# A decoder layer in one kernel: the second norm moved into the attention rounds, and the retention heads interleaved

## The chip, the cores and the metric

The kernel runs on one core of one Trainium2 chip. The metric is the device time of one execution in microseconds (us), taken as the median of several runs. Engines are named as in the profile: PE (TensorE matmul, with PEld for its weight loads), DVE (VectorE), ACT (ScalarE), POOL (GpSimd) and SP (SyncE, which issues nearly all DMAs). Semaphore waits order the engines; each engine and each DMA queue works through its own list in order.

## The reference

`x` is 8 batches of 256 tokens by 512 features, 2048 tokens in all. Three sublayers follow one another, each on a layer norm of `x`, each added to `x`:

```python
x = x + attn(layernorm(x))                 # 16 heads of 128, q and k with rms norm, softmax
x = x + retention(layernorm(x), ctx, ctx)  # 4 heads of 128
x = x + experts(layernorm(x))              # 16 experts, top 4, and a shared one
```

The change lies in the second sublayer and at the end of the first. For each of the 4 retention heads, with `xh` and `kh` the head's 128 features of the normed `x` and of `ctx`:

```python
Q = xh @ Wh; K = kh @ Wh; V = kh @ Wh      # the same head weight
scores = Q @ K.T / sqrt(128)               # per batch, 256 x 256
A = maximum(abs((scores * decay).sum(over the 8 batches)), 1.0)
O = A @ V                                  # one A for all batches of the head
Y = (O - mean(O)) / sqrt(var(O) + eps) * gamma + beta   # over all 512 features
out = (relu(x @ gate_w) * Y) @ out_w       # x: the normed input of the sublayer
```

## The kernel before

Every matmul of the reference is three matmuls on the chip: `matmul3` (L80, L81, L82) multiplies high by low, low by high and high by high halves of operands that were split into a high part (written by ACT) and a low part (DVE subtracts the high part from the whole).

**Attention** (`attention`, L120) runs 32 rounds, 4 groups of 4 heads by 8 batches; `rounds()` gives the order and every engine has its own `body(i, b, g)`. A round does the scores of round i, the projections of round j = i + 1 (6 of 12 matmuls each, from the tile `xt`), the flips of the probabilities, `weigh` (probabilities times values) for four heads and the output projection. `xt` holds one batch of the normed and transposed `x`, as high and low halves, and has one buffer: SP loads it from the DRAM tensor `xt_scratch` (L277) once PE has finished the projections of the batch before. In the rounds of the first group the first norm is done on the side: DVE normalises a token tile, PE transposes it (L426), ACT writes the high half (`turned_high`), DVE the low half (L710) into the one buffer `turned`, and SP stores it to `xt_scratch` (`keep`, L295, two DMAs of 512 KB a batch). The last group (rounds 24 to 31) finishes `x` batch by batch and takes the statistics for the second norm (L794).

**Retention** (`retention`, L903) is a block "heads" and a block "mix", with a barrier between them. "heads" does the second norm of all 16 token tiles at its start (transposes L1013, high halves L1114, low halves L1178) into `xT`, which stays in SBUF. Then the 4 heads follow one another: `head(0, True)` and a loop over heads 1 to 3. Within a head, keys, queries and values are projected quarter by quarter (512 tokens each), interleaved with the scores; then a chain on DVE (times `decay`, negate and clip, maximum) and ACT and DVE again (high and low half of A, L1261) leads to the output, 24 matmuls, which ACT reads out (L1159). DVE takes the statistics of O (`head_stats`, L1196) one head later. SP's `load_head` (L979 to L991) loads the head's weight, its decay mask and its four quarters of `ctx`. At the end SP loads `gate_w` into `w_raw`.

```python
keys(0); keys(1); ln_flips()   # first head only
queries(0); values(0); keys(2); queries(1); values(1); scores(0)
keys(3); queries(2); values(2); scores(1)
queries(3); values(3); scores(2); scores(3)
output()
```

"mix" (L1283 on) splits the gate weights (ACT L1481, DVE L1534), loads the first tiles of `xT` (SP L1360) and `out_w` (L1366, after the gate weights are split, since both use `w_raw`), does the group norm, and then goes through the 16 tiles: gate, gate times Y (L1568), flip, output projection, third norm, router. After it come the experts, which the change does not touch.

Of the kernel before, what the change touches and what calls it, by code (L numbers as in the profile page):

```python
# [15 lines left out]
P = 128  # L16
B, S, E = 8, 256, 512
N = B * S
# [101 lines left out]
def attention(nc, x, stats, mean, rstd, xt, w, w_raw, ident, neg_half, x_dram, xt_dram, wqkv, wo, q_scale, k_scale,  # L120
# [10 lines left out]
    READY = 3  # L131
    with Space(nc, "attn") as s:
# [90 lines left out]
        def rounds(eng, first, body, between=None):  # L223
# [38 lines left out]
        def _(sp):  # L262
# [29 lines left out]
            def keep(b):  # L292
                for tile in range(2):
                    sp.wait_ge(turned_lo, 2 * b + (tile - 3))
# [3 lines left out]
                sp.wait_ge(turned_kept, 16 * (2 * b - 2))  # L298
# [21 lines left out]
            with sp.Fori(1, B - 3) as b:  # L320
                load_x(b + 3)
                due = sp.to_reg(6 * b + 6)
                keep(b + 1)
                load_xt(b + 1, b + 1, due)
                clear(b)
            with sp.Fori(B - 3, B - 1) as b:
                due = sp.to_reg(6 * b + 6)
                keep(b + 1)
# [18 lines left out]
            with sp.Fori(0, B - 1) as b:  # L347
                load_xt(b + ((G - 1) * B + 1), b + 1)
# [3 lines left out]
        def _(pe):  # L352
# [67 lines left out]
            def turn(i, tile):  # L420

                pe.wait_ge(xn_ready, 2 * i + (tile + 1))
# [20 lines left out]
            def body(i, b, g, more=True, refill=None, last=False, ln=None):  # L443
                j = i + 1
                new = g if refill == "v" else None
# [6 lines left out]
                if ln is not None:  # L452
                    turn(i, 0)
# [9 lines left out]
                if ln is not None:  # L463
                    turn(i, 1)
# [9 lines left out]
                if ln is not None:  # L474
                    pe.wait_ge(turned_lo, 2 * i + 2)
# [28 lines left out]
        def _(act):  # L504
# [54 lines left out]
            def turned_high(i, tile):  # L559
                act.wait_ge(xn_turned, 2 * i + (tile + 1))  # L560
                if tile > 0 or not isinstance(i, int) or i > 0:
                    act.wait_ge(turned_kept, 32 * i + 16 * tile)
# [3 lines left out]
            def body(i, b, g, more=True, refill=None, last=False, ln=None):  # L566
                j = i + 1
                exponentials(i, 0)
# [7 lines left out]
                if ln is not None:  # L576
                    turned_high(i, 0)
# [61 lines left out]
        def _(dve):  # L639
# [58 lines left out]
            def normalise_x(i, tile):  # L698

                t = 2 * i + (tile + 4)  # L700
                if tile == 0 and (not isinstance(i, int) or i > 0):
                    dve.wait_ge(rstd_ready, i)
                    dve.wait_ge(xn_turned, 2 * i)
# [4 lines left out]
            def turned_low(i, tile):  # L708
                dve.wait_ge(turned_hi, 2 * i + (tile + 1))
# [14 lines left out]

            def body(i, b, g, more=True, refill=None, last=False, ln=None):
                j = i + 1
                maxima(i, 0)
# [7 lines left out]
                if ln is not None:  # L735
                    normalise_x(i, 0)
# [3 lines left out]
                if ln is not None:  # L740
                    turned_low(i, 0)
# [7 lines left out]
                if ln == "all":  # L749
                    stats_of(i, 0)  # L750
                invert_sums(i, 2)
# [3 lines left out]
                if ln is not None:  # L755
                    normalise_x(i, 1)
# [6 lines left out]
                if ln == "all":  # L763
                    stats_of(i, 1)
                oT_low(i, 1)
# [3 lines left out]
                if ln is not None:  # L769
                    turned_low(i, 1)  # L770
                pT_low(i, 2)
                oT_low(i, 2)
                split_some(g, refill, 6)
                if ln == "all":
# [90 lines left out]
        def _(pool):  # L865
# [10 lines left out]
            def inverse_std(i):  # L876
                pool.wait_ge(var_ready, i + 1)
                nc.gpsimd.tensor_tensor(rstd[:, bass.ds(2 * i + 6, 2)], var[:, :], neg_half[:, 0:2],
                                        ALU.pow).then_inc(rstd_ready, 1)

            def body(i, b, g, more=True, refill=None, last=False, ln=None):
                for u in range(HG):
                    if more:
                        inverse_rms(i + 1, u)
                    normalise(i, u)
                if ln == "all":
# [1647 lines left out]
```

## Time and profile before

| What | Value |
|---|---|
| Median of 3 runs | 2324.42 us (2323.6 to 2325.28) |
| Profiled execution, its own time | 2324.74 us |
| Its span in the profile | 2322.8 us |
| PE busy | 2182.8 us, 94% of the span |
| PEld, DVE, ACT, POOL busy | 1924.7, 1397.3, 984.7, 460.4 us |
| Mean granted clock of PE | 0.975 of full speed |
| DMA, moved in all | 341.72 MB, mean 147 GB/s |

The profiled execution lies 0.3 us above the median of the runs, and its span leaves out 1.9 us around it. The span falls into attention (to 1098 us), the heads of the retention (1098 to 1228.5), the mix (from 1228.5) and the experts. Near 1100 us, in slices 19 and 20 of the page's 40, PE's busy share is lowest and the granted clock dips: that is the second norm at the start of "heads".

### The profile page before, as it was taken

Reading aid. Unit: us, or ns where it says so; the run is one execution under the profiler, and the core shown is the slowest. Engines: PE = TensorE matmul, PEld = TensorE weight load, DVE = VectorE, ACT = ScalarE, POOL = GpSimd, SP = SyncE. Lnnn points to the kernel's source line nnn. Section 1 sums busy time; section 2 is a strip of 40 time slices with the busy share of each in tenths; the row PEclk is TensorE's granted clock in tenths of the full one; section 3 lists DMA queues with packets and bytes.
Section 4 is the critical chain, followed back from the end, with each engine's and each line's share of the span. In section 5 each row is a group of like instructions: output and inputs, shape, how many; then the busy total and the mean of one; then the engine's idle time right before and its main releaser. Section 6 shows DMA issues by size and latency. Waiting matters only on the chain. (4 is left out here: it accounts for less than half of the span.)

```text
span 2322.8 us, 38540 instructions
## 1 busy us (share of the span) xinstructions
PE 2182.8 (94%) x13202; PEld 1924.7 (83%) x13202; DVE 1397.3 (60%) x2514; ACT 984.7 (42%) x2062; POOL 460.4 (20%) x451
## 2 busy tenths in 40 slices
PE   6999999999999999997787979999999999999987
PEld 4888888888888888886566759999999999999986
DVE  5666665556555666654776735425666666665555
ACT  3444444445444444443442221215666666664110
POOL 1222232222222232222004400720000000000333
PEclk9999999999999999998798989999999999999998
DMA  6323322222222300110114542855888888887566
GB/s 225 100 101 104 105 91 73 72 72 99 84 72 72 101 33 29 36 36 10 38 47 122 160 150 87 320 193 186 269 287 274 272 281 274 277 265 266 180 216 207
DMA packets 165440, 341.72 MB, mean 147 GB/s; under 512 B 9472, under 2 KB 97152, under 8 KB 155520
## 3 DMA queue, kind: packets, MB, share of 16 engines
q1 hardware_dynamic: 155136, 307.33, 40.4%
q0 software_dynamic: 10240, 33.56, 4.2%
q8 instruction: 37, 0.61, 0.1%
q14 instruction: 27, 0.22, 0.0%
HBM read 248.58 MB, written 83.89 MB: 143 GB/s over the span
## 5 line engine op out<-in xcount | busy, mean ns | idle before, releaser
L80 PE MATMUL attn_bank<-weights_w,weights_xt 128*128 128x512 f32 x768 | 308.9, 402 | 13.5 <-DVE attn_qk L656 5.0
L81 PE MATMUL attn_bank<-weights_w,weights_xt 128*128 128x512 f32 x768 | 303.6, 395 | 0.0
L82 PE MATMUL attn_bank<-weights_w,weights_xt 128*128 128x512 f32 x768 | 303.0, 395 | 0.0
L868 POOL TENSOR_TENSOR attn_rms<-attn_sums,all_neg_half 128x4 f32<-128x4 f32 x128 | 132.5, 1035 | 746.0 <-DVE attn_sums L652 746.0
L545 ACT ACTIVATE attn_probs<-attn_bank,attn_neg_max 128x256 f32<-128x256 f32 x256 | 119.1, 470 | 298.6 <-DVE attn_neg_max L675 298.6
L80 PE MATMUL moe_gate<-moe_hT,moe_g_w 128*128 (+1 forms) x736 | 208.1, 283 | 10.1 <-DVE moe_g_w L2212 10.1
L80 PE MATMUL moe_up<-moe_hT,moe_u_w 128*128 (+1 forms) x736 | 210.3, 286 | 0.0
L82 PE MATMUL moe_gate<-moe_hT,moe_g_w 128*128 (+1 forms) x736 | 208.4, 283 | 0.0
L81 PE MATMUL moe_gate<-moe_hT,moe_g_w 128*128 (+1 forms) x736 | 208.3, 283 | 0.0
L82 PE MATMUL moe_up<-moe_hT,moe_u_w 128*128 (+1 forms) x736 | 207.7, 282 | 0.0
L81 PE MATMUL moe_up<-moe_hT,moe_u_w 128*128 (+1 forms) x736 | 207.6, 282 | 0.0
L2030 POOL DMA_INDIRECT moe_got<-slot_out,moe_slot x64 | 68.0, 1063 | 704.1 <-DMA slot_out<-moe_y 610.7
L652 DVE TENSOR_REDUCE attn_sums<-attn_squares 128x4 f32<-128x516 f32 x128 | 88.4, 691 | 189.8 <-ACT attn_squares L525 189.4
L80 PE MATMUL moe_down<-moe_d_w,moe_act_w 128*128 128x512 f32 (+1 forms) x416 | 166.3, 400 | 16.4 <-DVE moe_act_w L2247 15.6
L80 PEld LDWEIGHTS attn_bank<-weights_w,weights_xt 128*128 128x128 f32 x768 | 146.3, 190 | 41.6 <-issue 6.7
L82 PEld LDWEIGHTS attn_bank<-weights_w,weights_xt 128*128 128x128 f32 x768 | 145.9, 190 | 31.7
L81 PEld LDWEIGHTS attn_bank<-weights_w,weights_xt 128*128 128x128 f32 x768 | 146.2, 190 | 23.8
L81 PE MATMUL moe_down<-moe_d_w,moe_act_w 128*128 128x512 f32 (+1 forms) x416 | 165.0, 397 | 0.0
L82 PE MATMUL moe_down<-moe_d_w,moe_act_w 128*128 128x512 f32 (+1 forms) x416 | 163.7, 393 | 0.0
L80 PEld LDWEIGHTS moe_gate<-moe_hT,moe_g_w 128*128 128x128 f32 x736 | 137.6, 187 | 13.0 <-DMA moe_hT<-xt_scratch 10.2
L2161 ACT ACTIVATE moe_act_w<-moe_act_full 128x512 fp32r<-128x512 f32 x120 | 57.1, 520 | 196.7 <-PE moe_down L82 193.5
L872 POOL TENSOR_TENSOR attn_probs<-attn_probs,attn_inv_sum 128x512 f32<-128x512 f32 x128 | 135.5, 1059 | 22.8 <-DVE attn_inv_sum L680 22.8
(327 smaller groups left out, 5710.5 us busy)
## 6 DMA issues: line engine op xcount, KB each, us to landing
moe_d_raw<-in_w_down SPq DMA_DIRECT2D x48, 768.0 KB, 5.7
moe_g_raw<-in_w_gate SPq DMA_DIRECT2D x48, 704.0 KB, 5.1
moe_u_raw<-in_w_up SPq DMA_DIRECT2D x48, 704.0 KB, 4.8
moe_hT<-xt_scratch SPq DMA_DIRECT2D x32, 1024.0 KB, 5.7
weights_xt<-xt_scratch SPq DMA_DIRECT2D x31, 1024.0 KB, 6.4
slot_rows<-attn_zeros SPq DMA_DIRECT2D x24, 1024.0 KB, 8.6
moe_x_rows<-slot_rows SPq DMA_DIRECT2D x32, 512.0 KB, 5.5
slot_out<-moe_y SPq DMA_DIRECT2D x32, 512.0 KB, 6.2
```

Source lines behind the costliest of these rows:

```text
L80: nc.tensor.matmul(out, a_hi, b_lo, start=start, stop=False)
L81: nc.tensor.matmul(out, a_lo, b_hi, start=False, stop=False)
L82: return nc.tensor.matmul(out, a_hi, b_hi, start=False, stop=stop)
L545: last = nc.scalar.activation(probs[:, u % 2, tile, :], score_bank[u % 2][:, tile * S:(tile + 1) * S], ACT.Exp, bias=neg_max[:, u, tile:ti ...
L652: nc.vector.reduce_sum(sums[:, n, :], squares[:, n % 2, :, :], AX_X).then_inc(summed, 1)
L868: nc.gpsimd.tensor_tensor(rms[:, n, :], sums[:, n, :], neg_half[:, 0:HG], ALU.pow).then_inc(rms_ready, 1)
L872: nc.gpsimd.tensor_tensor(probs[:, u % 2, :, :], probs[:, u % 2, :, :], inv_sum[:, u, :].unsqueeze(2).to_broadcast([P, 2, S]), ALU.mult).t ...
L2030: nc.gpsimd.indirect_dma_start(out=got[:, t % 2, k, :], out_offset=None, in_=slot_out, in_offset=bass.IndirectOffsetOnAxis(ap=slot[:, t, k ...
L2161: last = nc.scalar.activation(act_w[k, HI, it, :], act_full[k, it, :], ACT.Copy)
```

## The change

It has three parts.

1. **Second norm in the attention rounds.** In the last group the rounds 25 to 31 now also normalise the batch that the round before finished (batch b − 1 in round b). DVE adds the moments (`second_moments`, 7 small operations), two normalise and two low-half operations; PE two turns of 4 transposes; ACT two high halves; POOL one `inverse_std`; SP two stores of 512 KB to `xt_scratch` (`keep`), which for five of the rounds stand ahead of the next `xt` load on SP. Only batch 7, two tiles, is normed at the start of "heads".
2. **Heads interleaved.** The loop over heads is written out as `first()`, `both(h)` three times and `last(3)`. `both(h)` puts the keys and queries of head h + 1 between the scores of head h and its output, and the values of h + 1 after the output. The normed `x` of batches 0 to 6 is loaded from `xt_scratch` head by head (`load_turned`, two DMAs of 917,504 bytes a head in runs of 1 KB). The high half of `ctx` is written by ACT, the low half by POOL. The keys' high and low halves lie in `gw`, the quarters of `ctx` in `xs`.
3. **Gate weights in the last head.** `gate_w`, its split and the first two tiles for "mix" are done in `last(3)`; "mix" loses them, and its load of `out_w` no longer waits.

```diff
@@ rounds: last group @@
-                body(b + (G - 1) * B, b, G - 1, last=True)
-            body(G * B - 1, B - 1, G - 1, more=False, last=True)
+                body(b + (G - 1) * B, b, G - 1, last=True, ln="second")
+            body(G * B - 1, B - 1, G - 1, more=False, last=True, ln="second")
@@ SP, last group @@
-            with sp.Fori(0, B - 1) as b:
-                load_xt(b + ((G - 1) * B + 1), b + 1)
+            load_xt((G - 1) * B + 1, 1)
+            load_xt((G - 1) * B + 2, 2)
+            with sp.Fori(0, B - 3) as b:
+                due = sp.to_reg(6 * b + 6 * ((G - 1) * B + 3))
+                keep(b, b + FIRST_TURNS)
+                load_xt(b + ((G - 1) * B + 3), b + 3, due)
+            for b in (B - 3, B - 2):
+                keep(b, b + FIRST_TURNS)
@@ PE, round @@
+                    turn(i, k, 0 if ln == "second" else 1)
                 weigh(i, 1)
                 flip_probs(i, 2)
                 if more:
                     project(j, 4, new)
+                if ln == "second":
+                    turn(i, k, 1)
                 weigh(i, 2)
@@ ACT, round @@
                 if ln is not None:
-                    turned_high(i, 1)
+                    turned_high(k, 0 if ln == "second" else 1)
                 pT_high(i, 2)
                 oT_high(i, 2)
+                if ln == "second":
+                    turned_high(k, 1)
                 pT_high(i, 3)
@@ heads, SP @@
+                load_hw(0)
+                load_ctx(0, 0)
+                load_ctx(0, 1)
+                load_turned(0, first_in)
+                load_ctx(0, 2)
+                load_ctx(0, 3)
+                load_decay(0)
+                load_turned(1, second_in)
+                for h in range(2, RH):
+                    load_turned(h, rest_in)
+                for h in range(1, RH):
+                    sp.wait_ge(hw_ready, h)
+                    load_hw(h)
+                    for n in range(NB):
+                        load_ctx(h, n)
+                    sp.wait_ge(decayed, 2 * h)
+                    load_decay(h)
+                sp.wait_ge(v_flipped, NB * RH)
                 sp.dma_start(w_raw[:, :, :], gate_w...)
@@ heads, PE @@
+                def both(h):
+                    new = h + 1
+                    scores(h, 0)
+                    keys(new, 0)
+                    scores(h, 1)
+                    queries(new, 0)
+                    scores(h, 2)
+                    keys(new, 1)
+                    scores(h, 3)
+                    queries(new, 1)
+                    keys(new, 2)
+                    queries(new, 2)
+                    keys(new, 3)
+                    queries(new, 3)
+                    output(h, True)
+                    for n in range(NB):
+                        values(new, n)
@@ heads, ACT, first() @@
+                    for n in (2, 3):
+                        keys_whole(0, n)
+                        keys_high(0, n)
+                        ctx_high(1, n - 2)
+                    for n in range(NB):
+                        queries_high(0, n)
+                    for n in range(NB):
+                        values_high(0, n)
@@ heads, last(3) on ACT; DVE writes the low halves the same way @@
+                    for c in range(EC):
+                        nc.scalar.activation(gw[:, HI, c, :], w_raw[:, c, :], ACT.Copy).then_inc(gw_hi, 1)
@@ mix, SP @@
-                tile_in(0, 0)
-                tile_in(1, 1)
-                sp.wait_ge(w_ready, EC)
                 sp.dma_start(w_raw[:, :, :], out_w.rearrange("(c p) n -> p c n", p=P)).then_inc(w_loaded, 16)
```

How the instructions stand, on ACT in a round of the last attention group. Before (`attn_oT` is the high half of a head's result, `attn_pT` of its probabilities):

```order
L557 ACTIVATE attn_oT<-attn_bank 128x256 [waits attn_o_done]
L552 ACTIVATE attn_pT<-attn_bank 128x512 [waits attn_p_flipped]
L557 ACTIVATE attn_oT<-attn_bank 128x256 [waits attn_o_done]
L552 ACTIVATE attn_pT<-attn_bank 128x512 [waits attn_p_flipped]
L557 ACTIVATE attn_oT<-attn_bank 128x256 [waits attn_o_done]
```

Now, in the same place:

```order
L572 ACTIVATE attn_oT<-attn_bank 128x256 [waits attn_o_done]
L575 ISA
L577 REGISTER_ALU [waits attn_xn_turned]
L578 ACTIVATE attn_turned<-attn_bank 128x512 [waits attn_turned_kept]
L567 ACTIVATE attn_pT<-attn_bank 128x512 [waits attn_p_flipped]
L572 ACTIVATE attn_oT<-attn_bank 128x256 [waits attn_o_done]
L575 REGISTER_ALU
L577 REGISTER_ALU [waits attn_xn_turned]
L578 ACTIVATE attn_turned<-attn_bank 128x512 [waits attn_turned_kept]
L567 ACTIVATE attn_pT<-attn_bank 128x512 [waits attn_p_flipped]
L572 ACTIVATE attn_oT<-attn_bank 128x256 [waits attn_o_done]
```

The two high halves of the norm stand ahead of the probabilities of the third and the fourth head, and each waits for `turned_kept`, the landing of the store before it.

On SP at the start of "heads", before (`ret_w_raw` takes the quarters of `ctx`):

```order
L984 DMA heads_hw_raw<-in_head_w 128x128
L986 DMA heads_decay<-in_decayT 128x512
L991 DMA ret_w_raw<-in_ctxT 128x512 x2
L991 DMA ret_w_raw<-in_ctxT 128x512 [waits heads_ctx_ready] x2
```

Now (`all_rows` takes the quarters of `ctx`, `second_xT` the normed `x`):

```order
L1043 DMA heads_hw_raw<-in_head_w 128x128
L1049 DMA all_rows<-in_ctxT 128x4x128 x2
L1039 DMA second_xT<-xt_scratch 128x7x256 x2
L1049 DMA all_rows<-in_ctxT 128x4x128 [waits heads_ctx_ready] x2
L1053 DMA heads_decay<-in_decayT 128x512
L1039 DMA second_xT<-xt_scratch 128x7x256 x6
L1043 DMA heads_hw_raw<-in_head_w 128x128 [waits heads_hw_ready]
L1049 DMA all_rows<-in_ctxT 128x4x128 [waits heads_ctx_ready] x4
L1053 DMA heads_decay<-in_decayT 128x512 [waits heads_decayed]
```

All eight loads of the normed `x`, for all four heads, stand ahead of the weight and the first quarter of `ctx` of head 1.

On ACT in the same stretch, before, from the end of the norm on (`heads_qT` is the queries' high half, `heads_v` the values', `heads_kT` the keys'):

```order
L1130 ACTIVATE heads_qT<-heads_bank 128x512 [waits heads_q_done]
L1135 ACTIVATE heads_v<-heads_bank 128x2x256 [waits heads_v_flipped]
L1123 ACTIVATE ret_w_raw<-heads_bank 128x512 [waits heads_v_flipped,heads_k_done]
L1125 ACTIVATE heads_kT<-heads_bank 128x512
L1130 ACTIVATE heads_qT<-heads_bank 128x512 [waits heads_q_done]
```

Now, from the end of the norm of batch 7 on (`ret_w_raw` and `ret_gw` are the keys, `ret_xs` the high half of a quarter of `ctx`):

```order
L1225 ACTIVATE ret_w_raw<-heads_bank 128x512 [waits heads_k_done]
L1219 ACTIVATE ret_gw<-heads_bank 128x512 [waits heads_k_done]
L1231 ACTIVATE ret_xs<-all_rows 128x512 [waits heads_k_done,heads_ctx_loaded0]
L1225 ACTIVATE ret_w_raw<-heads_bank 128x512 [waits heads_k_done]
L1219 ACTIVATE ret_gw<-heads_bank 128x512 [waits heads_k_done]
L1231 ACTIVATE ret_xs<-all_rows 128x512 [waits heads_k_done,heads_ctx_loaded1]
L1238 ACTIVATE heads_qT<-heads_bank 128x512 [waits heads_q_done] x4
L1244 ACTIVATE heads_v<-heads_bank 128x2x256 [waits heads_v_flipped] x4
```

The first two quarters of head 1's `ctx` (the two L1231 rows) stand ahead of all queries and values of head 0.

## Rows read from the trace of the kernel before

**Rows 1.** Busy time by stretch: us, each engine's busy (x), PEclk, DMA share, GB/s.
```profile
145.05:178.97 33.92, 32.53 (x186) 27.86 (x186) 21.93 (x49) 14.68 (x40) 8.76 (x9) 1.00 0.34 108
932.20:964.10 31.90, 31.66 (x178) 27.02 (x177) 18.82 (x38) 13.94 (x38) 8.06 (x8) 1.00 0.10 33
1098.20:1131.00 32.80, 19.01 (x70) 12.97 (x70) 21.92 (x46) 11.62 (x20) 2.90 (x1) 0.57 0.13 43
1177.90:1201.80 23.90, 19.28 (x112) 16.32 (x112) 18.22 (x47) 11.49 (x22) 0.00 (x0) 1.00 0.17 58
```

**Rows 2.** First group's norm: timeline (start, us, engine, line, what) and DMA issues.
```profile
135.47 0.60 PE L426 MATMUL attn_bank<-all_ident,attn_xn 128*128 128x128 f32 x4
139.43 0.68 DVE L710 TENSOR_TENSOR attn_turned<-attn_bank,attn_turned 128x512 fp32r<-128x512 f32 x1
xt_scratch<-attn_turned SPq DMA_DIRECT2D x2, 512.0 KB, 3.5
```

**Rows 3.** Last group: timeline of a round's end and the next round's start, load's landing.
```profile
958.42 0.69 DVE L656 TENSOR_TENSOR attn_qk<-attn_bank,attn_rms 128x512 f32<-128x512 f32 x1 [0.73 <-POOL attn_rms L868]
963.75 0.28 PE L80 MATMUL attn_bank<-attn_pT,attn_v 128*128 128x256 f32 x1
972.44 0.39 PE L80 MATMUL attn_bank<-weights_w,weights_xt 128*128 128x512 f32 x1
...
DMA to landing us min/median/max: 4.7/4.7/4.7
```

**Rows 4.** Kernel's start: a small load on SP's queue, its issue and its landing.
```profile
4.54 0.47 SPq L306 DMA_DIRECT2D attn_scale_in<-in_q_scale  x1
attn_scale_in<-in_q_scale SPq DMA_DIRECT2D x1, 0.5 KB, 9.4
```

**Rows 5.** Busy DMA engines in the experts' and attention's stretches, columns as Rows 1.
```profile
967.00:968.00 1.00, 1.00 (x6) 0.83 (x5) 1.00 (x4) 1.00 (x4) 0.00 (x0) 1.00 1.08 459
1281.00:1282.00 1.00, 1.00 (x6) 0.82 (x5) 0.00 (x0) 0.03 (x1) 0.00 (x0) 1.00 0.99 289
1365.00:1366.00 1.00, 1.00 (x6) 0.47 (x5) 0.00 (x0) 0.00 (x0) 0.00 (x0) 1.00 1.02 335
```

**Rows 6.** Start of "heads": first load and its landing, first queries, last values.
```profile
1100.06 0.34 SPq L984 DMA_DIRECT2D heads_hw_raw<-in_head_w  x1
heads_hw_raw<-in_head_w SPq DMA_DIRECT2D x1, 64.0 KB, 1.8
1131.03 0.80 PE L80 MATMUL heads_bank<-second_xT,heads_hw 128*128 128x512 f32 x1 [1.50 <-DVE second_xT L1178]
1143.61 0.68 DVE L1221 TENSOR_TENSOR heads_v<-heads_bank,heads_v 128x512 fp32r<-128x512 f32 x1
```

**Rows 7.** One head on PE: last value flip, first and last late score, output's first and last.
```profile
1189.92 0.60 PE L1042 MATMUL heads_bank<-all_ident,ret_w_raw 128*128 128x128 f32 x4
1190.27 0.36 PE L80 MATMUL heads_bank<-heads_qT,heads_kT 128*128 128x256 f32 x1
1193.10 0.28 PE L82 MATMUL heads_bank<-heads_qT,heads_kT 128*128 128x256 f32 x1
1196.00 0.50 PE L80 MATMUL heads_bank<-heads_v,heads_a 128*128 128x512 f32 x1 [2.62 <-DVE heads_a L1261]
1201.35 0.39 PE L82 MATMUL heads_bank<-heads_v,heads_a 128*128 128x512 f32 x1
```

**Rows 8.** Start of "mix": gate split, `out_w` split, first gate times Y, `out_w`'s landing.
```profile
1228.54 0.63 ACT L1481 ACTIVATE mix_gw<-ret_w_raw 128x512 fp32r<-128x512 f32 x1 [2.18 <-PEq L59]
1240.15 2.20 ACT L1481 ACTIVATE mix_ow<-ret_w_raw 128x512 fp32r<-128x512 f32 x4 [9.43 <-DMA ret_w_raw<-in_out_w]
1245.24 0.68 DVE L1568 SCALAR_TENSOR_TENSOR mix_wy<-mix_gate,mix_y 128x512 f32<-128x512 f32 x1
ret_w_raw<-in_out_w SPq DMA_DIRECT2D x1, 1024.0 KB, 8.4
```

More of the change, by code:

```diff
@@ L131, in attention @@
     READY = 3
+    FIRST_TURNS = B - 2
+    FIRST_STATS = B - 3
     with Space(nc, "attn") as s:
@@ L451, in body @@
                     project(j, 1, new)
-                if ln is not None:
-                    turn(i, 0)
+                if ln in ("all", "turn"):
+                    turn(i, k, 0)
                 flip_probs(i, 0)
@@ L575, in body @@
                 split_some(g, refill, 1)
-                if ln is not None:
-                    turned_high(i, 0)
+                if ln in ("all", "turn"):
+                    turned_high(k, 0)
                 pT_high(i, 0)
@@ L739, in body @@
                 invert_sums(i, 1)
-                if ln is not None:
-                    turned_low(i, 0)
+                if ln in ("all", "turn"):
+                    turned_low(k, 0)
                 pT_low(i, 0)
@@ new lines, in values @@
+                def values(h, n):
+                    pe.wait_ge(k_full_ready, NB * h + (n + 1))
+                    if n >= 2:
+                        pe.wait_ge(v_ready, NB * h + (n - 1))
+                    else:
+                        pe.wait_ge(q_ready, NB * h + (n + 3))
+                    for q in range(4):
+                        last = nc.tensor.transpose(v_bank[n % 2][:, q * P:(q + 1) * P],
+                                                   k_full[:, n, q * P:(q + 1) * P], ident[:, :])
+                    last.then_inc(v_flipped, 1)
@@ L1095, in head, with first, last @@
                             last.then_inc(o_done, 1)
-                head(0, True)
-                with pe.Fori(1, RH) as h:
-                    head(h, False)
+                def first():
+                    keys(0, 0)
+                    keys(0, 1)
+                    ln_flips()
+                    keys(0, 2)
+                    keys(0, 3)
+                    pe.wait_ge(ln_ready, 2)
+                    pe.wait_ge(first_in, 32)
+                    for n in range(NB):
+                        queries(0, n)
+                    for n in range(NB):
+                        values(0, n)
+                    pe.wait_ge(second_in, 32)
+                def both(h):
[15 more added lines that the diff above has]
+                        values(new, n)
+                    if isinstance(h, int):
+                        pe.wait_ge(rest_in, 32 * (RH - 2))
+                def last(h):
+                    for n in range(NB):
+                        scores(h, n)
+                    output(h, False)
+                overlapped(pe, first, both, last)
             def v_view(part, n):
@@ L1166, in _, with last @@
+                def last(h):
+                    a_high(h, 0)
+                    a_high(h, 1)
+                    act.wait_ge(gate_w_loaded, 16)
+                    act.wait_ge(scored, NB * RH)
+                    for c in range(EC):
+                        nc.scalar.activation(gw[:, HI, c, :], w_raw[:, c, :], ACT.Copy).then_inc(gw_hi, 1)
+                    for n in range(4):
+                        read_output(h, n)
+                overlapped(act, first, both, last)
             @block.vector
```

600 lines of the change are left out of this document (325 added, 275 removed).

## The prediction

> **What bounds the kernel now.** I first read the busy shares of the page (PE 94%), then the busy time by stretch, to see where PE is not the bound, and last the timeline of the places that the change touches. The stretches fall into three kinds. A round of the last attention group is bound by PE: 31.66 us busy of 31.90 [rows 1]. Each instruction put on PE there lengthens the round by its own time, and other engines have room as long as they deliver in time. In the heads PE is idle for a fifth: 19.28 us of 23.90 in one head, and 19.01 of 32.80 at the start of "heads", where the granted clock is 0.57, much of the stretch at the lower of the two levels, 1.2 GHz [rows 1]. There PE waits for the chain of the norm, so here the change looks for its gain. At the start of "mix" PE waits for weights: ACT idles 9.43 us for `out_w` [rows 8].
>
> **Part 1, the norm in the attention rounds (costs).** Seven rounds get the work that the rounds of the first group have. On PE a turn costs 0.35 us (four transposes from 135.47 to the next matmul at 135.82; the row's 0.60 holds the pipeline's tail) [rows 2], 0.7 for two. The wait counts for more. ACT's `turned_high` of the second tile waits for the landing of the first tile's store, since `turned` has one buffer, and behind it on ACT stand the probabilities of head 3, for which PE's last `weigh` waits. The chain, in the times of a round of before: DVE's last `scale_rows` starts at 958.42 and is through by 959.1 [rows 3]; the low half of tile 0 takes 0.6 of 0.68 [rows 2], to 959.7; the store is issued at 959.9 and lands 3.5 later [rows 2], at 963.4; ACT then writes the high half of tile 1 (0.6) and of the probabilities (0.5), to 964.65; DVE the two low halves, to 965.5. PE starts head 3's `weigh` at about 965.65 in place of 963.75 [rows 3]: +1.9 a round, the two turns hidden in it. Six rounds: +11.4; the last round has the same chain, its times at the lower clock, +2.1. **Sum +13.5.** Bounds: 0.7 a round, if the wait were free (+5), and 2.5 (+17), if the second store holds the next load too. That load: the second store issues at 965.2 and lands at 968.7, the load lands 4.7 later [rows 3] with 0.2 for its issue, at 973.6; the next round needs it at 972.44 [rows 3] plus 1.9, that is 974.3. It has 0.7 to spare. DVE's moments and POOL's `inverse_std` cost nothing: DVE has 13 us free in a round, POOL 24 [rows 1].
>
> **Part 2, the start of the heads (gains little).** Of the norm, 14 of 16 tiles go: from about 1108.5 to 1131.03 [rows 6], 22.5 us. But what takes its place is the queue. SP's queue is served in order: at the kernel's start a load of 0.5 KB behind others takes 9.4 us to land [rows 4]. Ahead of the first quarter of `ctx` of head 1 now stand 0.07 MB of weight, four quarters of `ctx` and the mask (1.31 MB), eight loads of the normed `x` (7.34 MB) and the next weight; with itself 9.04 MB. The loads of `x` come in runs of 1 KB from DRAM. Where such runs fill the queue they move 335 GB/s; runs of 512 B move 289, runs of 8 KB 459 [rows 5]. I take 330 for the 7.34 MB (22.2 us) and 289 to 330 for the rest, 512 B runs in the main (5.5 us): 27.7 us. The first load is issued at 1100.06 and its 64 KB land 1.8 later [rows 6], so data flow from 1101.2, and head 1's first quarter lands at **1129**, where before the first queries began at 1131.03. It matters for head 0 because ACT works in order and `ctx_high(1, 0)` stands ahead of the last keys and of all queries and values of head 0. From that landing to the first `both` I count 11.7 us: before, four quarters of queries and values with two of keys and three of scores took from 1131.03 to 1144.3, 13.3 us [rows 6]; the 36 score matmuls leave, at 0.12 each (24 of them from 1190.27 to 1193.10 [rows 7]) 4.3 us, but two banks in place of four make queries and values wait for their low halves, of which I take back 2.7. Bounds: 9 and 13.3. `both(0)` starts at 1140.7.
>
> By the Trainium skill, page "DMA: Bandwidth & Descriptors", section "Specifications", a transfer of at least 512 B reaches line rate, 435 GB/s; the 9.04 MB would take 20.8 us and the sum would be 7 us lower. The rows speak against it here: 1 KB runs at 335 lie well below the 459 of long ones [rows 5].
>
> **Part 2, the heads themselves (gains).** A head of before takes 23.90 us [rows 1]. A `both` has the same work on PE: 48 score matmuls at 0.12 (5.8 us), 24 projections and 24 of the output at 0.233 each (from 1196.00 to 1201.35 are 23 steps [rows 7]; 11.2), four value flips at 0.35 (1189.92 to 1190.27 [rows 7]; 1.4): 18.4. What goes is the wait of 2.62 for the decay chain ahead of the output [rows 7], which four projections now cover (12 matmuls, 2.8 us). What stays is a wait for low halves and for reads at the turns from queries to output and to values, 2.5 us. **20.9 a head**, three are 62.7, plus 1.0 as `both(0)` starts at a low clock after the idle stretch: 63.7. Bounds: 18.4, PE without a gap, and 23.9, no gain. ACT's longer list (four `ctx_high` a head, 2.4 us, and each waits some 4 us for a load that follows `ctx_ready`) costs nothing as long as it stays under PE: it has 12 us free in a head [rows 1]. The last head, scores 5.8, chain 2.6, output 5.6, reads and statistics up to the barrier 2.9 (its last output matmul to 1228.50, as before) and 0.8 for DVE's four gate splits ahead of the statistics: 17.7. The block ends at 1140.7 + 63.7 + 17.7 = 1222.1 in place of 1228.5: **−6.4**.
>
> **Part 3, the start of "mix" (gains).** Before, the gate split starts at 1228.54, `out_w` lands 8.4 after its issue, at 1240.1, and gate times Y starts at 1245.24, 16.7 us into the block [rows 8]. `out_w` now goes out at 0.9 into the block and not at 3.2, with less ahead of it in the queue: it lands at 7.8 in place of 11.6. **−3.8** (bounds −2.3, the earlier issue alone, and −6, if gate times Y then waits for nothing else).
>
> **Sum:** +13.5 − 6.4 − 3.8 = +3.3 on the profiled execution's 2324.74, 2328.0; its median lies 0.3 lower, so **2327.7 us**, 0.14% slower. A measurement of this kernel tells a change from none at about 0.2%, 4.6 us: "same" is 2319.8 to 2329.1.
>
> **The rivals.**
> - *The queue does not hold head 0 back* (the two loads of head 1 get through among the others, or ACT's queries do not wait for them). For it: nothing of before has so deep a queue in front of a small load with work waiting. Against: rows 4. Then `both(0)` starts after the queries of head 0, some 12.6 us earlier: 2315.1. Faster.
> - *A faster queue*, at the 459 GB/s of the long runs: 9.04 MB take 19.7 us, 8 less: 2319.7. Against: each row of shorter runs. By the Trainium skill's page "DMA: Bandwidth & Descriptors", section "Specifications", it would be nearly so.
> - *The rounds pay for the turns alone*, 0.7 each, because the store lands before ACT gets there or PE has slack at head 3: 13.5 becomes 5: 2319.2. Faster. For it: a round of the first group, which has the norm and more, is only 2.02 longer than one of the last [rows 1]. Against: there the tiles stand a half round apart, here one head.
> - *A slower queue* (ends slower): the 1 KB runs, taken with a stride from seven places, move 250 GB/s. 7.34 MB take 29.4 us in place of 22.2: +7.2, 2334.9. It decides from about 310 GB/s down, where the sum passes +0.2%. For it: 289 for the shortest runs [rows 5].
> - *The interleaving brings nothing*: the waits for low halves, for ACT and for `ctx` take what the chain gave back, a head stays at 23.9 and the change does not do what it says: 3 × 3.0 = +9, 2336.7. Against: PE has 18.4 us of work and no other engine over 19.
>
> **How the numbers follow.** My forecast has 0.55, its own range 2323 to 2332.5 (the bounds of the wait in the rounds and of the first head, taken together); most of that is "same" (0.37), the upper end "slower" (0.17), a hundredth faster. The queue that does not hold has 0.08, the fast queue 0.05, the cheap rounds 0.10: faster 0.24 in all with that hundredth. The slow queue has 0.15, no gain in the heads 0.07: slower 0.39. The range of 8 in 10 runs from 2315 to 2336: it takes in the faster rivals and the slow queue and leaves out the last rival and the far bounds.
>
> **What would show it.** Right, if a round of the last group takes 33.8 us, with ACT idle before the high half of tile 1 until a DMA of `xt_scratch` lands; if ACT idles near 1113 to 1129 at the high half of `ctx` of head 1, until that load lands, with PE idle too and its granted clock at the low level; if a `both` takes about 20.9 us; if gate times Y comes some 13 us into "mix". Wrong, if queries of head 0 run before 1120 (the first rival), if a round takes 32.6 (the third), if the queue is still busy with `x` at 1134 (the fourth), or if a `both` shows PE waiting over 4 us (the fifth).

## The result and the profile after

| | Before | After |
|---|---|---|
| Median, first set | 2325.26 us (6 runs, 2323.6 to 2326.09) | 2336.19 us (6 runs, 2330.22 to 2340.75) |
| Ratio, first set | | 1.0049, 95% interval 1.0039 to 1.006 |
| Median, second set | 2324.72 us (15 runs, 2322.11 to 2331.96) | 2332.38 us (5 runs, 2329.95 to 2334.62) |
| Ratio, second set | | 1.0035, 95% interval 1.0022 to 1.0049 |
| Profiled execution; span | 2324.74; 2322.8 us | 2335.9; 2334.1 us |
| PE busy; mean granted clock | 2182.8 us; 0.975 | 2181.6 us; 0.975 |

The change makes the kernel slower, by 0.49% in the first set of runs and 0.35% in the second. PE's busy time is the same; it waits longer. The forecast of 2327.7 us had the sign and the two waits that cost most, but was 8.5 us short of the first median, which lies just above the end of its range (2336).

Busy time by stretch of the kernel after: a round of the last attention group that waits for its load, a usual one, the start of "heads" up to the first `both`, and the three `both` (columns as in [rows 1]):

```profile
914.00:948.58 34.58, 33.08 (x185) 28.11 (x186) 21.61 (x50) 14.92 (x40) 9.26 (x9) 1.00 0.17 61
948.58:982.45 33.87, 32.75 (x185) 27.82 (x184) 21.68 (x51) 14.80 (x40) 9.26 (x9) 1.00 0.18 62
1117.58:1158.06 40.48, 14.12 (x48) 9.93 (x49) 10.04 (x19) 12.60 (x23) 7.83 (x7) 0.62 0.80 243
1158.06:1179.08 21.02, 19.13 (x115) 16.28 (x114) 11.92 (x22) 13.03 (x26) 5.18 (x4) 1.00 0.23 66
1179.08:1200.98 21.90, 19.38 (x115) 16.21 (x114) 14.82 (x38) 13.31 (x27) 5.18 (x4) 1.00 0.23 64
1200.98:1221.70 20.72, 19.10 (x115) 16.28 (x114) 13.41 (x36) 12.62 (x25) 2.59 (x2) 1.00 0.04 14
```

Against [rows 1], a round went from 31.90 to 33.87 and a head from 23.90 to 21.2. The start of "heads" is a stretch of waiting: PE is busy for 14 of 40 us at a mean clock of 0.62, while the DMA engines, at 0.13 before, are now busy for 0.80 of it.

Timeline of the kernel after, ACT, PE and the landing behind them, in a round and at the start of "heads" and of "mix" (start, us, engine, line, what; in brackets the idle time before and what ended it):

```profile
914.41 0.49 PE L80 MATMUL attn_bank<-weights_w,weights_xt 128*128 128x512 f32 x1 [0.54 <-DMA weights_xt<-xt_scratch]
...
971.49 0.60 ACT L578 ACTIVATE attn_turned<-attn_bank 128x512 fp32r<-128x512 f32 x1 [1.63 <-DMA xt_scratch<-attn_turned]
973.46 0.39 PE L80 MATMUL attn_bank<-attn_pT,attn_v 128*128 128x256 f32 x1 [0.86 <-DVE attn_pT L702]
...
1117.58 0.34 SPq L1043 DMA_DIRECT2D heads_hw_raw<-in_head_w  x1
1147.73 0.63 ACT L1231 ACTIVATE ret_xs<-all_rows 128x512 fp32r<-128x512 f32 x1 [13.64 <-DMA all_rows<-in_ctxT]
1151.11 0.79 PE L80 MATMUL heads_bank<-second_xT,heads_hw 128*128 128x512 f32 x1 [15.23 <-DVE heads_qT L1347]
...
1240.39 0.35 SPq L1514 DMA_DIRECT2D mix_gamma_b<-in_gamma  x1
1248.14 2.19 ACT L1639 ACTIVATE mix_ow<-ret_w_raw 128x512 fp32r<-128x512 f32 x4 [9.90 <-DMA ret_w_raw<-in_out_w]
1253.87 0.68 DVE L1721 SCALAR_TENSOR_TENSOR mix_wy<-mix_gate,mix_y 128x512 f32<-128x512 f32 x1
```

The reader sees both forecast waits by name. In a round, ACT waits 1.63 us for a store to `xt_scratch` before it may write the second tile's high half, and 0.86 of that comes through to PE at head 3's `weigh`. At the start of "heads", ACT waits 13.64 us for the first quarter of `ctx` of head 1, and PE waits 15.23 us for the low halves of head 0's queries, which stand behind it.

The DMA view of the kernel after, from 1118 to 1148, in 40 slices:

```profile
GB/s 40 130 221 128 180 309 299 360 385 374 358 347 327 293 309 348 359 350 348 347 348 350 350 348 347 348 347 350 350 347 348 350 345 350 348 348 335 307 283 101
second_xT<-xt_scratch SPq DMA_DIRECT2D x8, 896.0 KB, 9.9
```

The normed `x` in its runs of 1 KB moves at a level 348 GB/s. The first slices, in which head 0's weight and two quarters of `ctx` move in runs of 512 B, are slower, at 40 to 221 GB/s. What slows them isn't shown: SP does wait for `ctx_ready`, but only from 1120.1 on, when it has issued all of these and 1.8 MB of `x` behind them.

**Where the time went.** I compare four executions by the start of the same instruction, DVE's addition to `x`, at the ends of stretches. Each column is worked out as the stretch's length less that in the first profile of before; "again" are second profiles of both kernels, from the experiments. The marks at the ends of the last group and of the next stretch, first before, then after:

```profile
874.29 0.68 DVE L696 TENSOR_TENSOR all_x<-attn_bank,all_x 128x512 f32<-128x512 f32 x1
1096.29 0.69 DVE L696 TENSOR_TENSOR all_x<-attn_bank,all_x 128x512 f32<-128x512 f32 x1 [2.06 <-PE attn_bank L82]
1254.23 0.69 DVE L1579 TENSOR_TENSOR all_x<-mix_out,all_x 128x512 f32<-128x512 f32 x1 [1.32 <-PE mix_out L82]
```
```profile
877.38 0.68 DVE L714 TENSOR_TENSOR all_x<-attn_bank,all_x 128x512 f32<-128x512 f32 x1
1113.81 0.69 DVE L714 TENSOR_TENSOR all_x<-attn_bank,all_x 128x512 f32<-128x512 f32 x1 [2.06 <-PE attn_bank L82]
1264.05 0.69 DVE L1732 TENSOR_TENSOR all_x<-mix_out,all_x 128x512 f32<-128x512 f32 x1 [1.31 <-PE mix_out L82]
```

| Stretch (times of before) | Before again | After | After again |
|---|---|---|---|
| start to round 21 (to 773.74), unchanged | +0.1 | +1.6 | −1.0 |
| rounds 22, 23 (to 874.29), unchanged | +1.6 | +1.5 | +1.6 |
| last group (to 1096.29), norm in the rounds | −1.9 | **+14.4** | **+14.2** |
| heads and mix up to its first addition (to 1254.23) | −0.1 | **−7.7** | **−7.4** |
| rest of mix, to the experts' first addition (1402.12) | 0.0 | +0.9 | +0.8 |
| rest of the experts, unchanged | −0.4 | +0.6 | −2.6 |
| span | −0.7 | +11.3 | +5.6 |

The two rows that the change was costed in give +6.7 and +6.8. The rest, +4.6 and −1.2, lies where no cost was forecast, most of it in code that the change leaves alone. Most of it differs from execution to execution as much as between the kernels; whether that holds for rounds 22 and 23 stays open (see the last experiments).

### The profile page after: what moved, and what is told of

Same layout as the page of the kernel before. It is cut to its first block and busy times, and to the rows that moved or that the text cites. A ratio compares the mean times of both kernels' runs of the same rounds, so it can differ in the third digit from the quotient of the medians.

```text
span 2334.1 us, 38491 instructions
## 1 busy us (share of the span) xinstructions
PE 2181.6 (93%) x13202; PEld 1922.6 (82%) x13202; DVE 1386.4 (59%) x2531; ACT 990.6 (42%) x2078; POOL 486.8 (21%) x474
```

## The experiments

"Below the changed kernel" is reckoned from its first median, 2336.19 us. Its second, 2332.38, is 3.8 lower, so such a difference can be off by that much; a table at the end sets each run beside the kernel before of its own set and beside the stretches of the traces.

**The norm left out of the rounds** (`ln="second"` and the stores of the last group removed).

```diff
-                body(b + (G - 1) * B, b, G - 1, last=True, ln="second")
+                body(b + (G - 1) * B, b, G - 1, last=True)
-                keep(b, b + FIRST_TURNS)
                 load_xt(b + ((G - 1) * B + 3), b + 3, due)
```

> The changed kernel with the second norm left out of the attention rounds (no moments, normalise, turns, stores of batches 0 to 6; retention then loads the first norm's values of these batches, so that part of the computation is left out). My theory: the norm in the rounds costs 14.4 us (sum of the seven rounds in the trace of the changed kernel against before), so 2336.2 - 14.4 = 2321.8 us, rounds of the last group back to 31.9 us. Rival (the extra time lies in the granted clock or in the heads and not in the rounds): less than 7 us lower, 2329 or more.

Measured: 2317.11 us (5 runs), 0.9962 of before (0.9948 to 0.9975), 19.1 below the changed kernel, 15.3 below its second median. Busy time of a round of this kernel:

```profile
932.30:964.20 31.90, 31.67 (x178) 26.99 (x177) 18.79 (x39) 13.95 (x38) 8.07 (x8) 1.00 0.09 33
```

The round is back at 31.90, so the rounds carry the loss. By the trace the last group is 16.3 us shorter than in the changed kernel. That is 1.9 more than the 14.4, because the last round ran with less time at the low clock than in the first profile of before (a mean of 0.82 against 0.71 from 1068 to 1097), as it did in the second one (0.82, the table's −1.9).

**Head 1's weight and first two quarters ahead of the normed `x` of heads 1 to 3.**

```diff
                 load_decay(0)
+                sp.wait_ge(hw_ready, 1)
+                load_hw(1)
+                load_ctx(1, 0)
+                load_ctx(1, 1)
                 load_turned(1, second_in)
```

> The changed kernel with the weight and the first two quarters of ctx of head 1 loaded ahead of the normed x of heads 1 to 3. My theory (the queue's order holds head 0 back): the first quarter of head 1 lands some 16 us after the first load's issue in place of 30.1, the first both starts some 28 us after it in place of 40.5, and the time falls by 12, to 2324 us. Rival (it is the amount: the normed x has to be in before the heads can run at all): the wait moves to the normed x of heads 1 to 3, and the time falls by no more than 4, to 2332.

Measured: 2323.88 us (12 runs), 0.999 of before (0.9979 to 1.0), 12.3 below the changed kernel. Timeline of this kernel, the block's first load, ACT's work on that quarter, PE's first score of the first `both`:

```profile
1116.73 0.35 SPq L1043 DMA_DIRECT2D heads_hw_raw<-in_head_w  x1
1135.54 0.63 ACT L1236 ACTIVATE ret_xs<-all_rows 128x512 fp32r<-128x512 f32 x1 [0.61 <-DMA all_rows<-in_ctxT]
1143.12 0.36 PE L80 MATMUL heads_bank<-heads_qT,ret_gw 128*128 128x256 f32 x1
```

The first `both` starts 26.4 us into the block, not 40.5; ACT waits 0.61 us for the quarter, not 13.64. The order of the queue is the cause. Not all of the 14.1 is kept: the later quarters of head 1 still stand behind the normed `x`, PE waits for one of them, and this `both` takes 26.0 us (to 1169.15), not 21.0. By the trace, heads and mix up to the first addition are 9.4 us shorter than in the changed kernel.

```profile
1155.57 0.47 PE L80 MATMUL heads_bank<-ret_xs,heads_hw 128*128 128x512 f32 x1 [3.69 <-POOL ret_xs L1442]
```

**ACT's and DVE's work for head 1 behind head 0's queries and values.** The loads stay as they are; DVE's `split_head_w(1)` moves behind `values_low` likewise.

```diff
                         keys_high(0, n)
-                        ctx_high(1, n - 2)
...
                         values_high(0, n)
+                    ctx_high(1, 0)
+                    ctx_high(1, 1)
```

> The changed kernel with ACT's high halves of the first two quarters of ctx of head 1, and DVE's split of head 1's weight, behind the queries and values of head 0; loads as they are. My theory (the late load matters because ACT works in order): head 0's queries run at once, the first both starts some 31 us after the first load's issue, when that quarter lands, in place of 40.5, and the time falls by 9, to 2327 us. Rival (it is the amount or the order of the loads alone): the first both still starts at 40, 2336 us.

Measured: 2324.79 us (11 runs), 0.9991 of before (0.9981 to 1.0001), 11.4 below the changed kernel. Timeline, the same first load and score, and PE's first keys of head 1:

```profile
1118.31 0.35 SPq L1043 DMA_DIRECT2D heads_hw_raw<-in_head_w  x1
1143.38 0.36 PE L80 MATMUL heads_bank<-heads_qT,ret_gw 128*128 128x256 f32 x1
1150.56 0.76 PE L80 MATMUL heads_bank<-ret_xs,heads_hw 128*128 128x512 f32 x1 [5.51 <-POOL ret_xs L1438]
```

The first `both` starts 25.1 us into the block, sooner than the 31 I expected, as its first scores need no `ctx` of head 1. Then PE waits 5.51 us for that `ctx`, which lands as late as ever, and this `both` takes 29.9 us. So the loss needs both: a late load, and unrelated work queued behind it on ACT. By the trace this fix takes 8.5 us back, the other one 9.4.

**Two buffers for the turned tile** (`turned` gets a leading index `tile`; both tiles wait for the stores of the batch before alone).

```diff
-                if tile > 0 or not isinstance(k, int) or k > 0:
-                    act.wait_ge(turned_kept, 32 * k + 16 * tile)
-                nc.scalar.activation(turned[:, HI, :, :], ...
+                if not isinstance(k, int) or k > 0:
+                    act.wait_ge(turned_kept, 32 * k)
+                nc.scalar.activation(turned[:, tile, HI, :, :], ...
```

> The changed kernel with two buffers for the turned tile, so that the high half of tile 1 does not wait for the store of tile 0. My theory (the wait for the store's landing costs 1.2 of the 2.0 us a round): rounds of 32.6 in place of 33.9, seven of them 9 us, 2327 us. Rival (the room is lost elsewhere: PE's turns and DVE's and ACT's longer lists, or the next load behind the stores): rounds stay at 33.5 or more, at most 3 us lower, 2333.

Measured: 2324.87 us (12 runs), 0.9997 of before (0.9983 to 1.001), 11.3 below the changed kernel. Busy time of a round of this kernel:

```profile
951.00:983.90 32.90, 32.64 (x186) 27.97 (x185) 21.75 (x50) 14.72 (x40) 9.34 (x10) 1.00 0.19 64
```

The round takes about 32.8 (its additions to `x` come 0.9 us later a round than before, where those of the changed kernel come 2.0 later), PE is busy again for all but 0.26 us of the 32.90. The turns, with what they add on the other engines, cost 0.9 a round, the wait for the store's landing 1.1. The last group is 9.6 us shorter than in the changed kernel, 6.7 of it in the six full rounds and 3.0 in the last one, whose length also differs from execution to execution.

**Part 3 undone** (the gate weights split in "mix", `out_w` behind them).

```diff
-                    for c in range(EC):
-                        nc.scalar.activation(gw[:, HI, c, :], w_raw[:, c, :], ACT.Copy).then_inc(gw_hi, 1)
@@ mix, SP @@
+                sp.wait_ge(w_ready, EC)
                 sp.dma_start(w_raw[:, :, :], out_w...
```

> The changed kernel with part 3 undone: the gate weights split at the start of mix, and the load of out_w behind that split, as before. My theory: the last head gets 0.8 us shorter, mix's start 3.3 us longer (gate times Y 16.7 us into the block in place of 13.5), 2338.7 us. Rival (gate times Y waits for the group norm or for the first tiles and not for out_w): no change, 2336 us.

Measured: 2335.82 us (6 runs), 1.0036 of before (1.0022 to 1.005): no different from the changed kernel. In the trace gate times Y comes 16.2 us into the block, 2.7 later than with part 3, but the first addition to `x` in "mix" only 1.6 later: in the changed kernel that piece ran slower. Busy time from gate times Y to that addition, after (the kernel before took 8.99 us at a mean clock of 0.81):

```profile
1253.87:1264.05 10.18, 9.44 (x33) 7.68 (x34) 5.26 (x10) 1.20 (x2) 6.88 (x6) 0.67 0.18 50
```

So the earlier start was partly given back to a lower granted clock (0.67), in the second profile of the changed kernel too (10.14 us at 0.67). Part 3 alone does not bring that on: the six other experiments that keep it and the new retention took 8.67 to 9.42 us there, at 0.73 to 0.80. What does stays open. In the times of the runs the gain of part 3 doesn't show.

**The interleaving undone**: in `both`, scores and output of head h, then keys, queries and values of h + 1, on PE, ACT and DVE alike.

```diff
-                    scores(h, 0)
-                    keys(new, 0)
...
+                    for n in range(NB):
+                        scores(h, n)
+                    output(h, False)
+                    for n in range(NB):
+                        keys(new, n)
+                        queries(new, n)
```

> The changed kernel with the heads' interleaving undone: in each both, scores and output of head h first, then keys, queries and values of head h + 1, on PE, ACT and DVE alike; loads as in the changed kernel. My theory (the interleaving gives 3 us a head): a head back to 24 us in place of 21.2, 2345 us. Rival (the gain of the heads comes from the prefetch and the split of ctx on ACT and POOL): a head stays within 1 us of 21.2, at most 2339 us.

Measured: 2361.18 us (5 runs), 1.0153 of before (1.0138 to 1.0169): 25 above the changed kernel, three times what I expected. Busy time of its three heads:

```profile
1158.42:1187.34 28.92, 20.70 (x116) 16.53 (x114) 11.58 (x23) 13.76 (x26) 5.09 (x4) 0.98 0.16 48
1187.34:1220.34 33.00, 25.24 (x114) 20.07 (x113) 14.49 (x39) 13.67 (x26) 5.10 (x4) 0.81 0.14 42
1220.34:1250.63 30.29, 23.01 (x114) 18.67 (x113) 13.80 (x37) 12.65 (x24) 2.56 (x2) 0.89 0.04 9
```

A head takes 29 to 33 us, well over the 23.90 of before, so this is not the old order: there a head's keys, values and scores overlapped each other, here keys, queries and values run in a row, with PE waiting for `ctx` and low halves between them, and two of the heads with a lowered clock. What PE waited for longest in three heads (us in total, times, longest), of the kernel before, of the changed one and of this one:

```profile
PE heads_bank L80 <- DVE heads_a L1261: 7.9, 3, 2.6
PE heads_bank L80 <- DVE heads_ctx L1206: 3.4, 3, 1.2
```
```profile
PE heads_bank L1123 <- DVE heads_v L1352: 4.0, 3, 1.5
PE heads_bank L80 <- DVE heads_qT L1347: 1.5, 3, 0.5
```
```profile
PE heads_bank L80 <- DVE heads_a L1354: 8.5, 3, 2.8
PE heads_bank L1123 <- DVE heads_qT L1330: 6.1, 5, 1.4
PE heads_bank L80 <- POOL ret_xs L1415: 4.4, 6, 1.1
```

The wait for A behind the decay chain is gone in the changed kernel and back in this one: that is what the interleaving hides. How much it gives over the old order this run doesn't show. A head gained 2.7 by the windows (23.90 to a mean of 21.2), with the new loads and the new split of `ctx` in it.

**All fixes together**: two buffers, the next `xt` load not behind the landing of the stores, head 1's first loads early, ACT's and DVE's work for head 1 late.

```diff
-                keep(b, b + FIRST_TURNS)
+                keep(b, b + FIRST_TURNS, False)
                 load_xt(b + ((G - 1) * B + 3), b + 3, due)
```

> The changed kernel with all fixes: two buffers for the turned tile, the next load of a round not behind the landing of the stores, head 1's weight and first two quarters of ctx ahead of the normed x of heads 1 to 3, and ACT's and DVE's work for head 1 behind head 0's queries and values. My theory: the fixes of the rounds (-11) and of the start of the heads (-12) add up, with 1 to 2 more as PE then has both head 0's queries and head 1's keys at hand: 2312 us, below both kernels. Rival (they share their gain, for example as the queue's amount becomes the wait): 2318 or more.

Measured: 2313.7 us (6 runs), 0.9948 of before (0.9931 to 0.9965), 22.5 below the changed kernel: the fixes of the rounds and of the heads add up, and the result beats both kernels, the one before by 12.9. The timeline of its start of "heads":

```profile
1107.27 0.34 SPq L1044 DMA_DIRECT2D heads_hw_raw<-in_head_w  x1
1133.17 0.36 PE L80 MATMUL heads_bank<-heads_qT,ret_gw 128*128 128x256 f32 x1
1137.33 0.79 PE L80 MATMUL heads_bank<-ret_xs,heads_hw 128*128 128x512 f32 x1 [2.49 <-DVE heads_hw L1387]
```

The first `both` starts 25.9 us into the block, no sooner than with either fix of the heads alone; the two fixes of the heads share their gain, and the 1 to 2 us that I expected on top did not come. PE waits 2.49 for head 1's weight, which DVE now splits last.

**The norm in the rounds alone, with the retention of before** (which norms all tiles itself again), in two runs:

> The attention of the changed kernel with the retention of the kernel before, which norms all tiles again itself (the norm in the rounds is then done for nothing). My theory: rounds +14.4 us and nothing else, 2340 us. Rival (about 3 us more come from code that the change leaves alone, as in the trace of the changed kernel, where round 22 has a stretch at the low clock and is 1.6 longer): 2343 us, with that stretch in round 22 if it comes with the attention's program, without it if it comes with the retention's.

> The attention of the changed kernel with the retention of before, once more: in its first profile the last gathers of the experts took 8 us longer than in any other. My theory (scatter): the tail back to 92 us, the rounds again +14, the median still some 15 to 20 over before. Rival (it belongs to this program): the tail again some 8 longer.

Measured: 2347.86 us, 1.0088 (1.0074 to 1.0102), and 2346.35 us, 1.0097 (1.0081 to 1.0112). By the trace the last group is 13.7 and 14.5 longer than in the first profile of before, as in the changed kernel. In the first of the two the experts took 8.3 longer than before, in the second 0.1 less: that was scatter. The medians are 21 us up, 7 more than the rounds show; what the rest is stays open, so these runs bear out the 14 of the rounds by their traces alone. Neither has the low clock in round 22.

**Both kernels once more**, to see the scatter:

> The kernel before, unchanged, to see how far the stretches that the change leaves alone scatter between two executions. My theory (some 5 us of the changed kernel's 11 are scatter of unchanged code: the clock at the start, a stretch at the low clock in round 22, the last gathers of the experts): these stretches differ from the first profile by 1 to 3 us each, and round 22 may show the low clock. Rival (they belong to the changed program): start, round 22 and tail as in the first profile within 0.5 us.

> The changed kernel, unchanged, for the same reason. My theory: the seven rounds again +14 to +15 us against before, heads and mix again -7 to -8 (their causes are fixed), the rest different by 1 to 3 us from the first profile; median 2331 to 2337 us. Rival (the rest belongs to the changed program): all stretches as in the first profile within 0.5 us, round 22 with the low clock.

Measured: before 2325.49 us, 1.0002 of itself (0.9992 to 1.0013); after 2332.38, as in the table above. Busy time of the same 6 us in round 22, first of the first profile of before, then of its second one, then of the second one of after:

```profile
797.00:803.00 6.00, 5.70 (x37) 5.13 (x38) 2.93 (x6) 2.69 (x6) 0.00 (x0) 1.00 0.31 85
```
```profile
797.00:803.00 6.00, 5.63 (x23) 4.67 (x24) 2.63 (x5) 1.91 (x4) 0.00 (x0) 0.72 0.28 85
```
```profile
797.00:803.00 6.00, 6.00 (x29) 5.11 (x28) 2.32 (x4) 2.14 (x5) 0.00 (x0) 0.72 0.46 167
```

In all three PE has just idled for 1.89 us, waiting for DVE. In the first the granted clock stays at the upper level, in the others it drops to the lower one, 1.2 GHz, for part of the stretch. The kernel before can show it too, so it does not need the change. But all nine profiles with the changed retention have it, and of the four with the retention of before one does. Whether the change makes it likelier, and so whether the 1.6 us in round 22 are in part its cost, stays open.

**All runs side by side**, in us. The stretches are reckoned as in the table above, the medians less that of the kernel before in the same set:

| Run | Last group | Heads and mix to its first addition | Median |
|---|---|---|---|
| changed kernel, first and second time | +14.4, +14.2 | −7.7, −7.4 | +10.9, +7.7 |
| no norm in the rounds | −1.9 | −7.0 | −8.5 |
| head 1's loads first | +14.8 | −17.1 | −1.7 |
| ACT's and DVE's work later | +14.5 | −16.2 | −0.8 |
| two buffers | +4.8 | −6.9 | −0.7 |
| part 3 undone | +14.2 | −6.2 | +9.2 |
| interleaving undone | +14.2 | +18.3 | +34.6 |
| all fixes | +5.1 | −17.7 | −12.9 |
| norm in the rounds alone, first and second time | +13.7, +14.5 | +0.2, +0.6 | +21.3, +21.6 |

Each edit moves the stretch that it touches and leaves the other within about 1 us.

## Why the prediction missed

**Right in sign and in its two waits, short in size.** Both waits that the forecast put a price on are there, under the names it gave. A round: 33.8 forecast, 33.87 measured. The first `both`, 40.6 us after the first load was issued by the forecast (1140.7 less 1100.06): 40.48. A `both`, 20.9: 21.02, 21.90 and 20.72, three in 63.6 against 63.7. That sum fits by luck: it held 1.0 for a low clock in the first `both`, which ran at 1.00, and it was the second that took longer. Of the rivals, the queue that doesn't hold head 0 back, the cheap rounds and the interleaving that brings nothing did not come about; nor did the slow queue (348 GB/s, I took 330).

**The terms of the sum that were mis-sized.**
- Rounds: +13.5, measured +14.4 and +14.2. The excess is in one round of 34.65 (948.58 less 913.93, from DVE's statistics of one round to those of the next): the first load behind the stores was late for PE by 0.54 us (the row at 914.41). I had given it 0.7 to spare.
- Heads: −6.4, measured −5.6 (128.45 us from the block's first load to the first of "mix" before, 122.81 after). The quarter landed 30.1 us after the first load and not 28.9, since the first slices moved 40 to 221 GB/s where I had taken 289 to 330; from there to `both` it was 10.3 and not 11.7. The last head, from its scores to the first load of "mix", took 18.7, not 17.7.
- Mix: −3.8, measured −3.25 at gate times Y (13.5 us into the block, not 12.9, as DVE's split of `out_w` ran 4.69 us in place of 4.03), and about 1.2 of that was lost again by the first addition to `x`, at the lower clock. The split before and after:

```profile
1240.82 4.03 DVE L1632 TENSOR_TENSOR mix_ow<-ret_w_raw,mix_ow 128x512 fp32r<-128x512 f32 x4 [3.15 <-ACT mix_ow L1481]
```
```profile
1248.80 4.69 DVE L1785 TENSOR_TENSOR mix_ow<-ret_w_raw,mix_ow 128x512 fp32r<-128x512 f32 x4 [2.29 <-ACT mix_ow L1639]
```

Together +6.7 in place of +3.3. Each term is within 2 us, but the forecast is the small difference of a loss of 13.5 and gains of 10.2, and all three erred to the same side.

**The step that failed outright** is the one that set the result beside one median of three runs and costed everything outside the three terms at nothing. Of the 8.5 us that the forecast fell short, 3.4 are the three terms and 4.6 the other stretches of the first profile; the rest is the profiled execution, which lay 0.3 below its kernel's first median now and 0.3 above it before. Such stretches differ by some 5 us between executions: the last round by 1.9 and round 22 by 1.6 between the two profiles of before, the start by 2.6 between the two of the changed kernel, the experts by 8 between the two of the norm in the rounds alone. The runs of before, 2323.6 to 2325.28 when I predicted, later spread from 2322 to 2333. In the second profile of the changed kernel the same stretches gave −1.2, and its median was 3.8 lower. How much of the 4.6 is chance and how much, as in round 22, may come with the change stays open. By my estimate, a range with 5 us of this in it would have ended near 2341.

**The rule weighed.** I had set against the rows the Trainium skill, page "DMA: Bandwidth & Descriptors", section "Specifications", by which transfers of 512 B and more reach line rate, 435 GB/s. The trace shows a plateau of 348 GB/s for these runs of 1 KB, so here it isn't reached. The same section's limit of HBM for one core, some 358 GB/s, lies close to that plateau, though [rows 5] show 459 for long runs. That row is of a single microsecond, with a DMA share of 1.08; over 5 us at the start of the kernel before (5 to 10) the loads from DRAM move 412, which is above that limit too. My own rates came from the wrong transfers: the row of 335 is of stores to DRAM and that of 289 of copies within SBUF (both in "mix"), while the normed `x` is loaded from DRAM. That 330 came near the 348 was partly luck.

## What to carry to other kernels

Before a prefetch is put on a queue, list what stands behind it in the queue, and then what stands on the compute engine behind the one instruction that waits for it: here, 7.3 MB of normed `x`, most of it for later heads, and one `ctx_high` in ACT's list cost some 9 us by the traces (11 to 12 reckoned from the first median), and moving either one gave most of it back. A store from a single buffer is a wait in the middle of the round; a second buffer (4 KB a partition in all) took 9.6 us off the last group. Where a forecast is the difference of large terms, its range has to hold the error of each, and the scatter of the code that isn't touched, seen in more than three runs.

## What the runs showed that I had not expected

The same wait of PE, 1.89 us in round 22, is followed by a stretch at the low clock in some executions and by none in others, of one and the same kernel: a mean of 0.72 against 1.00 over 6 us, 1.6 us a time. And a kernel's own median moves more than I had thought, 3.8 us for the changed kernel from one set to the other: reckoned from its first median, two buffers took 11.3 us off where the trace shows 9.6, reckoned from the second 7.5.
